# A one-core language-model block: query/key/value weights in three loads, prepared before the LoRA factors, and a new order of steps in the last batch

## The edit

The qkv weights are loaded by three DMAs, a third of the columns each, with a semaphore of its own. Five matmuls on a constant tile (`keep_warm(5)`) stand on TensorE between `w_sums(0)` and `first_turn_a`. On ScalarE `centred_hi(1, 2)` stands ahead of the rounding of the LoRA B factor and of the four `lora_tiles`, and `centred_hi(2, 0)` behind those and ahead of the rounding of the turned A factors; `v_copy(b0, 0)` follows `y_hi` of the second pair. On VectorE both `centre` steps and `centred_lo(1, 2)` stand ahead of `first_copies(0)`, the scaling and stacking of LoRA B lie between them, and `norm_stats` is divided so that `norm_sums` runs ahead of `second_stack` and `norm_whole` behind `y_lo`. In the last batch the projection of tile 3 follows that of tile 2 directly, and the three `ffn` follow; the turned h2 of its second part goes to PSUM bank 2.

```diff
--- before.py
+++ after.py
@@ -177,8 +177,9 @@
         misc = ps[:, 7, :]
 
 
-        s_cst, s_idx, s_wqkv, s_wo, s_lb, s_factors, s_ff, s_bias = (
-            sem(n) for n in ("cst_loaded", "idx_loaded", "wqkv_loaded", "wo_loaded", "lora_b_loaded",
+        s_wqkv = [sem(f"wqkv_third{i}_loaded") for i in range(3)]
+        s_cst, s_idx, s_wo, s_lb, s_factors, s_ff, s_bias = (
+            sem(n) for n in ("cst_loaded", "idx_loaded", "wo_loaded", "lora_b_loaded",
                              "low_rank_loaded", "wff_loaded", "bias_loaded"))
         s_gzero, s_low, s_whi, s_wdone, s_lb2, s_lbhi = (
             sem(n) for n in ("group_zeros_ready", "low_rank_mm", "w_hi_ready", "w_ready", "lb2_ready", "lb_hi_ready"))
@@ -246,7 +247,7 @@
 
             if which == 0:
                 return ps[:, 7 - pair, :] if is_start(b) else misc
-            return ps[:, 5, :] if is_end(b) else misc
+            return ps[:, (5, 2, 5)[pair], :] if is_end(b) else misc
 
         def turned_part(which, b, pair, c):
             return turned(which, b, pair).rearrange("p (k t) -> p k t", k=KD)[:, :, 0:(c.stop - c.start) * P]
@@ -433,7 +434,7 @@
 
             def w_sums(j):
 
-                pe.wait_ge(s_wqkv, 16)
+                pe.wait_ge(s_wqkv[j], 16)
                 for k in range(KD):
                     last = mm(ps[:, j, 0:THIRD], ones, raw_qkv[:, k, j * THIRD:(j + 1) * THIRD],
                               start=(k == 0), stop=(k == KD - 1))
@@ -628,6 +629,7 @@
             b0 = Batch(0)
             w_sums(2)
             w_sums(0)
+            keep_warm(5)
             first_turn_a()
             w_sums(1)
             first_lora()
@@ -739,12 +741,12 @@
             e = Batch(BATCHES - 1)
             turn_y(1, e, 0)
             out_proj(e, (C - 2) * PAIRS, (C - 1) * PAIRS)
+            out_proj(e, (C - 1) * PAIRS, C * PAIRS)
+            turn_y(1, e, 1)
             ffn(e, 0)
-            turn_y(1, e, 1)
-            out_proj(e, (C - 1) * PAIRS, C * PAIRS)
+            turn_y(1, e, 2)
             pe.wait_ge(*misc_read.pop())
             ffn(e, 1)
-            turn_y(1, e, 2)
             ffn(e, 2)
 
 
@@ -824,11 +826,12 @@
 
 
             act.dma_start(cst[:, :], consts).then_inc(s_cst, 16)
-            act.dma_start(raw_qkv, wqkv.rearrange("(k p) n -> p k n", p=P)).then_inc(s_wqkv, 16)
+            for j in (2, 0, 1):
+                cols = slice(j * THIRD, (j + 1) * THIRD)
+                act.dma_start(raw_qkv[:, :, cols], wqkv[:, cols].rearrange("(k p) n -> p k n", p=P))\
+                    .then_inc(s_wqkv[j], 16)
             act.wait_ge(s_cst, 16)
             nc.scalar.activation(rden[:, 0:1], cst[:, 0:1], ACT.Silu)
-            act.wait_ge(s_lb2, 1)
-            copy(round_hi[:, 0:D], lb2).then_inc(s_lbhi, 1)
             def lora_tiles(c):
                 act.wait_ge(s_lball, 1)
                 return nc.scalar.activation(lb_tiles[:, c, :], lb_all[:, :], ACT.Copy,
@@ -840,22 +843,23 @@
                 copy(wqkv_hi[:, :, cols], raw_qkv[:, :, cols]).then_inc(s_whi, 1)
 
             b0 = Batch(0)
-            lora_tiles(0)
-            lora_tiles(1)
-            lora_tiles(2)
-            lora_tiles(3).then_inc(s_lbs, 1)
             centred_hi(1, 2)
+            act.wait_ge(s_lb2, 1)
+            copy(round_hi[:, 0:D], lb2).then_inc(s_lbhi, 1)
+            for c in range(C - 1):
+                lora_tiles(c)
+            lora_tiles(C - 1).then_inc(s_lbs, 1)
+            centred_hi(2, 0)
             act.wait_ge(s_atp0, 1)
             copy(round_hi[0:2 * COPIES * R, 0:P], misc[0:2 * COPIES * R, 0:P]).then_inc(s_ahi0, 1)
-            centred_hi(2, 0)
             act.wait_ge(s_low, 1)
             copy(low1[0:4, :], low_ps[0:4, 0:D]).then_inc(s_lowc, 1)
             hi_of_turned(ps[:, 6, 0:P], (s_atp, 1), s_ahi, (s_ast0, 1))
             y_hi(0, y1_hi, b0, 0)
             act.wait_ge(s_low, 2)
             copy(low2[0:50, :], low_ps[0:50, 0:D]).then_inc(s_lowc, 1)
+            y_hi(0, y1_hi, b0, 1)
             v_copy(b0, 0)
-            y_hi(0, y1_hi, b0, 1)
             v_copy(b0, 1)
             centred_hi(3, 1)
             for n in range(2, C):
@@ -956,11 +960,18 @@
                    lora_ps(b, pair), ALU.add).then_inc(s_h1, 1)
 
             def norm_stats(which, x, ready, b, pair):
+                norm_sums(which, x, ready, b, pair)
+                norm_whole(which, b, pair)
+
+            def norm_sums(which, x, ready, b, pair):
                 dve.wait_ge(*ready)
                 part = tiles(b, pair, which == 1)
                 for c in range(part.start, part.stop):
                     last = nc.vector.bn_stats(ln[which][:, c, :], x[:, c, :])
                 last.then_inc(s_stats[which], 1)
+
+            def norm_whole(which, b, pair):
+                part = tiles(b, pair, which == 1)
                 dve.wait_ge(s_cst, 16)
                 dve.wait_ge(s_stats[which], done(b, 2, pair + 1))
                 for c in range(part.start, part.stop):
@@ -1077,11 +1088,6 @@
             for x in (k_group, q_group):
                 last = nc.vector.memset(x[:, :, :].bitcast(F32), 0.0)
             last.then_inc(s_gzero, 1)
-            dve.wait_ge(s_lb, 16)
-            nc.vector.tensor_scalar(lb2, raw_lb, LORA_SCALE, None, ALU.mult).then_inc(s_lb2, 1)
-            dve.wait_ge(s_cst, 16)
-            dve.wait_ge(s_lbhi, 1)
-            stack(lb_all[:, :], round_hi[:, 0:D], lb2, lo_q).then_inc(s_lball, 1)
             def weight_lo(n, lo, whole, hi, slabs):
                 dve.wait_ge(s_whi, n)
                 return tt(lo[:, slabs, :], whole[:, slabs, :], hi[:, slabs, :].bitcast(F32), ALU.subtract)
@@ -1121,16 +1127,22 @@
                 dve.wait_ge(s_ahi, 1)
                 stack(a_stack[:, :], round_hi[:, 0:P], ps[:, 6, 0:P], lo_k).then_inc(s_ast, 1)
 
+            dve.wait_ge(s_cst, 16)
             centre(1, 2)
+            dve.wait_ge(s_lb, 16)
+            nc.vector.tensor_scalar(lb2, raw_lb, LORA_SCALE, None, ALU.mult).then_inc(s_lb2, 1)
+            centre(2, 0)
+            dve.wait_ge(s_lbhi, 1)
+            stack(lb_all[:, :], round_hi[:, 0:D], lb2, lo_q).then_inc(s_lball, 1)
+            centred_lo(1, 2).then_inc(s_wdone, 1)
             first_copies(0)
-            centre(2, 0)
             first_stack()
-            centred_lo(1, 2).then_inc(s_wdone, 1)
             first_copies(1)
             add_lora(b0, 0)
+            norm_sums(0, h1[:, 0, :, :], (s_h1, 1), b0, 0)
             second_stack()
-            norm_stats(0, h1[:, 0, :, :], (s_h1, 1), b0, 0)
             y_lo(0, y1_hi, y1_lo, b0, 0)
+            norm_whole(0, b0, 0)
             add_lora(b0, 1)
             norm_stats(0, h1[:, 0, :, :], (s_h1, 2), b0, 1)
             y_lo(0, y1_hi, y1_lo, b0, 1)
@@ -1248,10 +1260,10 @@
             y_lo(1, y2_hi, y2_lo, e, 0)
             add_attention(e, 1)
             norm_stats(1, h2, (s_h2, done(e, 2, 2)), e, 1)
+            add_attention(e, 2)
             y_lo(1, y2_hi, y2_lo, e, 1)
+            norm_stats(1, h2, (s_h2, done(e, 2, 3)), e, 2)
             add_ffn(e, 0)
-            add_attention(e, 2)
-            norm_stats(1, h2, (s_h2, done(e, 2, 3)), e, 2)
             y_lo(1, y2_hi, y2_lo, e, 2)
             add_ffn(e, 1)
             add_ffn(e, 2)
```

## The program it belongs to

```python
def tok(x, W, lora_A, lora_B):                 # x: 8 x 512 indices, D = 256, R = 8
    return W[x] + einsum('dr,rbs->bsd', lora_B, lora_A[:, x]) * 2.0
def attn(y, W_Q, W_K, W_V, W_O):               # 16 heads, one feature each for q and k, 64 for V
    q, k = tanh(y @ W_Q) * pi/4, tanh(y @ W_K) * pi/4
    V = y @ W_V
    heads = cos(q) * cumsum(cos(k) * V) + sin(q) * cumsum(sin(k) * V)
    heads /= cos(q) * cumsum(cos(k)) + sin(q) * cumsum(sin(k)) + 1e-6
    return einsum('deh,bthe->btd', W_O, heads)
def ffn(y, W, b, ld, lu, da, ua):
    return y @ W + b + y @ (ua @ (lu @ (ld @ da)))
h = tok(...)
h = h + attn(layernorm(h), ...)
h = h + ffn(layernorm(h), ...)
```

## The kernel as it stood

| | us |
|---|---|
| median of 3 runs | 388.64 |
| lowest and highest run | 387.87, 388.67 |
| time of the profiled execution | 388.04 |
| its span | 386.2 |
| TensorE busy | 377.4 (98%) |
| VectorE busy | 285.2 (74%) |
| ScalarE busy | 194.0 (50%) |
| GpSimd busy | 84.6 (22%) |
| time in the chain that ended last: TensorE | 87% |

### Profiler output for the unedited kernel

The page is one execution under the profiler, slowest core; times in us unless marked ns, Lnnn a source line. Parts: engine busy times, 40 slices in busy tenths (PEclk is TensorE's granted clock), DMA queues, the critical chain, the costliest instruction groups (busy, mean ns, idle before and its releaser), DMA issues.

```text
span 386.2 us, 8637 instructions
## 1 busy us (share of the span) xinstructions
PE 377.4 (98%) x3311; PEld 343.6 (89%) x3311; DVE 285.2 (74%) x579; ACT 194.0 (50%) x376; POOL 84.6 (22%) x134
## 2 busy tenths in 40 slices
PE   7999999999999999999999999999999999999996
PEld 5687888999989999899999999899998999989995
DVE  5878856888658784788748886587847887488674
ACT  3568466635436554445546354365544545463210
POOL 5601220007200180004500072001800013001223
PEclk9999999999999999999999999999999999999999
DMA  6700020002010021001110020100210000100011
GB/s 210 213 5 2 2 58 0 2 2 57 3 56 2 1 59 56 0 2 29 29 56 2 2 56 2 56 0 2 58 54 2 2 2 0 56 0 2 2 56 55
DMA packets 8274, 12.04 MB, mean 31 GB/s; under 512 B 1051, under 2 KB 6961, under 8 KB 8241
## 3 DMA queue, kind: packets, MB, share of 16 engines
q1 hardware_dynamic: 6288, 5.94, 4.7%
q0 software_dynamic: 1536, 4.33, 4.1%
q10 hardware_dynamic: 416, 1.28, 1.0%
HBM read 7.36 MB, written 4.19 MB: 30 GB/s over the span
## 4 chain that ended last, share of the span: by engine, by line
PE 87%; ACT 4%; POOL 2%; DVE 2%; issue 2%; DMA 1%; DVEq 0%; ACTq 0%; SPq 0%
PE ps L385 82%; PE ps L457 3%; PE ps L420 2%; ACT k_group L754 1%; POOL emb L347 1%; POOL emb L311 1%; DMA idx_sb<-in_idx 1%; DVE wts L1037 1%; ACT q_group L754 1%; ACT wo_hi L754 0%; ACT st_hi L754 0%; DVE st L938 0%; ACT y_hi L754 0%; PE ps L425 0%; DVE y_lo L974 0%
## 5 line engine op out<-in xcount | busy, mean ns | idle before, releaser
L1037 DVE TENSOR_TENSOR wts<-ps,cst 128x512 f32<-128x512 f32 x128 | 84.1, 682 | 3.7 <-PE ps L385 3.1
L385 PE MATMUL ps<-wo_hi,at_hi 128*128 128x256 f32 x256 | 73.6, 287 | 0.0
L385 PE MATMUL ps<-wo_lo,at_hi 128*128 128x256 f32 x256 | 72.1, 282 | 0.0
L385 PE MATMUL ps<-wo_hi,at_lo 128*128 128x256 f32 x256 | 71.8, 281 | 0.0
L337 POOL TENSOR_TENSOR ln_ve<-ln_mv,cst 128x2 f32<-128x2 f32 (+1 forms) x33 | 6.6, 199 | 283.5 <-DVE ln_mv L967 263.7
L385 PE MATMUL ps<-wqkv_hi,y_hi 128*128 128x352 f32 x192 | 64.3, 335 | 0.8 <-DVE y_lo L974 0.8
L385 PE MATMUL ps<-wts,V 128*64 128x128 f32 x1024 | 63.0, 276 | 0.0
L385 PE MATMUL ps<-wqkv_lo,y_hi 128*128 128x352 f32 x192 | 61.9, 322 | 0.0
L385 PE MATMUL ps<-wqkv_hi,y_lo 128*128 128x352 f32 x192 | 61.6, 321 | 0.0
L1061 DVE TENSOR_TENSOR at_lo<-ps,at_hi 128x512 fp32r<-128x512 f32 x64 | 43.9, 686 | 23.6 <-ACT at_hi L754 23.4
L763 ACT ACTIVATE V<-ps,ln_rstd 128x352 f32<-128x352 f32 x64 | 35.4, 555 | 48.8 <-PE ps L385 48.7
(11 more groups left out here) (96 smaller groups left out, 608.5 us busy)
## 6 DMA issues: line engine op xcount, KB each, us to landing
out_h<-outb SPq DMA_DIRECT2D x7, 512.0 KB, 2.8
wts<-in_wqkv ACTq DMA_DIRECT2D x1, 1056.0 KB, 5.9
outb<-in_wo SPq DMA_DIRECT2D x1, 1024.0 KB, 8.2
emb<-in_table,idx_cur POOLq DMA_INDIRECT x28, 2.9
raw_ff<-in_wff SPq DMA_DIRECT2D x1, 256.0 KB, 3.0
out_h<-outb SPq DMA_DIRECT2D x1, 256.0 KB, 2.1
out_h<-outb SPq DMA_DIRECT2D x2, 128.0 KB, 1.7
cst<-in_consts ACTq DMA_DIRECT2D x1, 198.5 KB, 2.7
```

Of the source, the lines that this page charges most:

```text
L385: return nc.tensor.matmul(*args, skip_group_check=True, **kw)
L1037: tt(wts[:, c % 2, g * HG:(g + 1) * HG, :], ps[:, 5 + n % 2, :].rearrange("p (h t) -> p h t", t=P), causal.unsqueeze(1).to_broadcast([P, H ...
```

## Expected

TensorE is busy for 98% of the span, so only gaps at its two ends can move the time. The terms +2.6 + 0.4 - 0.3 - 0.4 give +2.3 us, 390.9 us, range 389.0 to 392.2 us.

## Timing with the edit

The edit hardly moved the run time (+0.49%).

The changed kernel took 389.68 us (median of 15 runs, 388.68 to 392.36) and the kernel before 388.01 us (median of 15, 387.78 to 388.83). The ratio is 1.0049 with a 95% interval of 1.0031 to 1.0066: slower by 1.2 to 2.6 us of 388.01. The profiled execution of the changed kernel took 389.25 us, its span 387.4 us, against 386.2 us before.

A forecast was written before the change was run, and what follows sets the result against it.

The forecast's parts named there:

- The delay of the first add: Start: LoRA chain queues behind weight work on ScalarE; first add at about 14.4 us, 2.6 us later than 11.83.
- The statistics ahead of the second stack: Start: statistics placed there delay the second LoRA product, which precedes the first qkv on TensorE, by about 0.4 us more.
- The earlier y_hi of the second pair: Third qkv product: y_hi coming earlier gives back an estimated 0.3 us.
- The end: Last batch: first two parts' feed-forward mostly fills the 0.93 us gap before the last; 0.4 us counted as gain.
- The sum: Whole kernel: +2.6 + 0.4 - 0.3 - 0.4 = +2.3 us, giving 390.9 us.
- the first two terms: Start: the later first LoRA add, +2.6 us, and the statistics ahead of the second stack, +0.4 us.
- The way to the other side: Start: if VectorE's centring bound the first add, 0.85 and 0.4 us are kept, 387.4 us; chance of faster 0.12.
- The three loads: Start: the earlier first third saves little; column sums, begun at 7.22 us before, gain 0.85 us at most.

## Review

### Why the prediction was right, and which terms were off

**The main cause of the slowdown: the LoRA chain stands behind the weights.** The changed kernel took 389.68 us against 388.01, slower as forecast. Its first LoRA add starts at 13.60 us instead of 11.83, the first qkv product at 16.72 instead of 14.88, and of that 1.65 us are still there when batch 1's A factors are turned (22.58 instead of 20.93 us). In the 351.5 us from there to the last batch nothing of it is made up. With the old order of these steps, the three loads kept and the five warming matmuls left out, the kernel took 387.05 us instead of 389.68, and its first add started at 11.09 us.

The loss has two layers. ScalarE made the four LoRA tiles (1.7 us) from 7.56 us on, while TensorE summed and VectorE centred the first weights and ScalarE had none to round; now it makes them from 10.03 us on, behind the weight rounding. The prediction put the old place of the tiles into the loading of the weights; in the trace of before the weights had landed by 7.22 us, and what the tiles filled was the wait for the first centred third, until 9.60 us. With the LoRA B work put ahead of the weights alone the kernel took 388.59 us, 1.1 us less than the changed one. Behind this layer lies the second: five warming matmuls of 2.3 us in TensorE's queue, ahead of the turning of the A factors. With the old order on ScalarE and VectorE but the five matmuls kept it took 388.78 us, no better; without them 387.05. The copy of the A factors, behind three weight steps on VectorE, is part of what that old order puts back; with the five matmuls in place its earlier start gained nothing, and without them it was not tried alone. Leaving out the five matmuls alone, with the chain still late, gained nothing: 390.87 us. The prediction has no term for these matmuls. In the changed kernel they are not in the chain, so its sum was not hurt by that, but the 1.7 us that they cost with the old order were not foreseen.

**The delay of the first add** was forecast as 2.6 us and measured as 1.77: this term was mis-sized. The tiles and the two roundings behind them on ScalarE were the right steps. Ahead of the tiles, the steps were to run from the early third's sum over its centring and rounding to LoRA B's rounding and stacking. The first warming matmuls were taken to end at 6.37 us as before, but ended at 5.5 in the changed kernel's execution, and the first third of the weights was there by then, so that its sum began at 5.38 us and its rounding at 7.78. And LoRA B's rounding, expected from 9.5 us, ran at 8.47. What held the stacking instead was VectorE: it stood behind the centring of the second third, whose sum had waited 0.49 us for its load, and this gave part of the gain back. The tiles started at 10.03 us instead of the 10.6 reckoned, and from there to the first add it was 3.57 us instead of 3.8.

**The statistics ahead of the second stack** were to cost 0.4 us. The second stack does start 0.42 us later after the first add (1.39 us instead of 0.97). Yet from the first add to the first qkv product it is 3.12 us against 3.05: of the 0.4 us only 0.07 count, because before the change that product was held by y_lo, which ended at 14.73 us, and y_lo now ends 0.15 us sooner after the add. So this term was mis-sized too: the delay was measured against a wait that had not been binding.

**The earlier y_hi of the second pair** was to give back 0.3 us; from the first qkv product to the turning of batch 1's A factors it is 5.86 us instead of 6.05, so 0.2.

**The end** was to give back 0.4 us. The idle time ahead of the last feed-forward fell from 0.93 to 0.73 us; from the turning of h2 in the last batch to the last add it is 10.68 us instead of 10.92, and the span ends about 0.2 us sooner after that add. With the new end alone the kernel took 387.48 us against 388.05, a ratio of 0.9981 (0.9970 to 0.9991): 0.6 us, of which some of the start's scatter is a part, as its first add was at 11.40 us in the trace. Size and direction held.

**The sum**, +2.3 us, compares with 1.67 us measured (1.2 to 2.6). The terms as the two traces have them, 1.77 + 0.07 - 0.19 - 0.44, give 1.2 us, which is the difference of the two spans; the other 0.5 us of the medians is within what single executions differ by. The direction and the main step, the tiles behind the weights in ScalarE's queue, were right; the excess is in the first two terms. The forecast of 390.9 us was also counted from 388.64 us, the median of 3 runs, while 15 runs gave 388.01: of the 1.2 us between 390.9 and 389.68, half comes from there. The way to the other side, that the first add hung on VectorE's centring and the change would keep its gains, fell: the second centring does stand in the chain (8.71 us), but the ScalarE queue behind it kept the loss, and putting the LoRA B work back moved the add by 0.96 us.

**The three loads** were judged to save little. That is what the runs bear out, with a size: with one load and all else changed the kernel took 390.25 us, 0.6 us more, and with three loads and the old order 387.05 us. By these medians they are worth some 0.6 us within the change, whose later chain costs more; in the old order their gain is not clear of the scatter. The three loads landed 3.9, 5.5 and 6.2 us after their issue in the changed kernel's trace, in the order in which they were issued. The Trainium skill, "DMA: Bandwidth & Descriptors", in its section on queues, rings and completion order, says that each DMA engine consumes the descriptors of a ring in order; the order of the three landings fits that, though no row here shows single descriptors.

### What to carry to other kernels

Work that an engine does while it waits for another costs nothing there, and in front of a chain it can cost much of its length: 1.7 us of tiles, with the rest of the LoRA B work, moved the first add by 0.96 us. So before an order is changed so that the new data is handled first, look at what each engine did while it waited. When one layer of a loss is undone, the trace has to be read again, since the next one (here the warming matmuls) may bind. Matmuls that keep TensorE busy are worth their time only in a gap that is really there: here they cost 1.7 us where the gap was closed, and saved some 1.2 us where it was open, the latter by four runs whose range (389.99 to 392.18 us) overlaps that of the changed kernel (388.68 to 392.36).

### What the runs showed of the hardware

With the five warming matmuls left out of the changed kernel, an idle time of 2.2 us on TensorE, between 8.2 and 10.4 us, was followed by a granted clock of 0.50 (the lower level of 1.2 GHz) from 11.3 to 21.4 us, in which TensorE was busy for 9.94 of 10.1 us; in between, from 10.4 to 11.3 us, it was busy for 0.82 us at a granted clock of 1.00. All four runs of this kernel had a mean granted clock of 0.987 to 0.996. The Trainium skill, "TensorE: Matmul & The Clock Gate", Part 1, describes a gate that lowers the clock to 1.2 GHz after idle time; the trace agrees in the two levels, 1.00 and 0.50, and in the idle time ahead of the fall. In the changed kernel four of 15 runs took 391.55 to 392.36 us at a mean granted clock of 0.991 to 0.995, while the other eleven took 388.68 to 389.90 us at 0.998 or more. That such a fall of the clock at the start is behind those four was not traced and stays open.

The first warming matmuls, the same twelve records in both kernels, took 5.28 us in the trace of before and 4.45 us in that of the changed kernel; with the new end alone, where the start is that of before, they took 4.55 us, and the first add was at 11.40 us instead of 11.83. The landing of the second third also differs: in three kernels that load the thirds alike its sum began at 7.22, 7.27 and 8.38 us. So differences of half a microsecond between single traces of these kernels, in the first 12 us, need not be differences between the kernels.
